# An audio tower on one core: router weight and expert bias moved behind the second expert layer, summed on GpSimd; the outer norm turned in the head bank; taps loaded once

### What does this kernel compute?

```python
w_eff = cos(phases) * w_real - sin(phases) * w_imag       # [64, 64, 16]
h = conv1d(x, w_eff)                                      # 'VALID': 235 positions
g = layernorm(h)                                          # the outer norm
for i in range(2):                                        # one step from a zero state
    xn = layernorm(g) * ln_w[i] + ln_b[i]
    xs, gate = split(xn @ in_w[i] + in_b[i])
    xc = silu(xs * conv_w[i, -1] + conv_b[i])
    dt_r, Bm, Cm = split(xc @ xproj_w[i])
    dt = softplus(dt_r @ dtproj_w[i] + dtproj_b[i])
    y = (dt * xc * sum(Bm * Cm) + D_param[i] * xc) * silu(gate)
    g = y @ out_w[i] + out_b[i] + g
h = h + g
f = layernorm(h)
cw = probabilities of the best two of softmax(f @ gate_w + gate_b), else 0
h = h + sum_e cw[e] * (gelu(f @ W1[e] + b1[e]) @ W2[e] + b2[e])
```

### Which lines change?

Each expert's output now goes to YB by itself (`start=True`), VectorE adds the expert's bias and multiplies by the router's weight in one operation on 128x472 (`scale`, four buffers), and GpSimd adds the eight results and the residual (`yadd`). The bias matmul, the split copies of the router's weights that it needed, the product on the GELU's output and the last addition on VectorE are gone. The weights are turned in YB and copied to SBUF by ScalarE; their rows are loaded once per partition half. The outer norm is turned in HEAD, copied by ScalarE, and added to the first layer's output on VectorE, where small matmuls added it before. The taps are loaded on 64 partitions, and not twice on 128; their phases are one row that TensorE spreads, and GpSimd multiplies the sine part. The orders of calls on all engines are new, with explicit loads of ScalarE's tables and 157 `keep_warm` matmuls in place of 165. A generality for chunks of unequal size came in, which leaves all sizes as they were.

```diff
         @block.tensor
             def project_out(l, c):
                 pe.wait_ge(u1_ready[l], 2 * c + 2)
                 for h in range(2):
-                    mm = pe.matmul(RING[l][0][rows(h), 0:W], ow[:, l, :], dt[l][:, half(h)],
-                                   start=True, stop=(l == 1))
-                if l == 0:
-                    pe.wait_ge(hn0_ready, c + 1)
-                    for n in range(NB):
-                        mm = pe.matmul(RING[0][0][rows(n % 2), cols(n // 2)], hn0[:, n * D:(n + 1) * D],
-                                       ident[0:U, 0:U], start=False, stop=(n >= NB - 2))
+                    mm = pe.matmul(RING[l][0][rows(h), 0:width(c)], ow[:, l, :], dt[l][:, half(h, c)], start=True, stop=True)
                 mm.then_inc(o_done[l], 1)
 
+            def turn_hn(c):
+                pe.wait_ge(hn0_ready, c + 1)
+                pe.wait_ge(al_ready[0], c + 1)
+                for g in range(size(c)):
+                    mm = pe.transpose(HEAD[:, cols(g)], hn0[:, g * 128:(g + 1) * 128], ident[0:U, 0:U])
+                mm.then_inc(hnt_done, 1)
...
             def expert_weights(c):
-                if first(c):
-                    pe.wait_ge(cwq_padded, 1)
                 pe.wait_ge(cw_ready, c + 1)
-                for g in range(G):
-                    mm = pe.transpose(HID[1][0:5 * EP, cols(g)],
-                                      cwq[:, g, :, :].rearrange("u s m -> u (s m)"), ident[0:U, 0:U])
+                reuse(pe, scaled, E * c)
+                if not isinstance(c, int) or c > 1:
+                    pe.wait_ge(acc_ready, c - 1)
+                for g in range(size(c)):
+                    mm = pe.transpose(YB[0:EP, cols(g)],
+                                      cwt[:, 2 * g:2 * g + 2, :].rearrange("u n e -> u (n e)"), ident[0:U, 0:U])
                 mm.then_inc(cwT_done, 1)
-
-            def expert_bias(c):
-                pe.wait_ge(cwH_ready, c + 1)
-                reuse(pe, acc_ready, c)
-                pe.matmul(YB[:, 0:W], b2r[:, :], cwH[:, :], start=True, stop=False).then_inc(b2_done, 1)
...
             def expert_out(e, c):
+                if e == 0:
+                    pe.wait_ge(cwT_ready, c + 1)
+                else:
+                    pe.wait_ge(scaled, E * c + e)
+                if e == TOKENS_AT:
+                    reuse(pe, acc_ready, c)
+                pe.wait_ge(gelu_done, 2 * E * c + 2 * e + 2)
                 for p in range(2):
-                    pe.wait_ge(prod_ready, 2 * E * c + 2 * e + p + 1)
-                    mm = pe.matmul(YB[rows(p), 0:W], w2s[:, e, :], gl[e % NGL][:, half(p)],
-                                   start=False, stop=(e == E - 1))
+                    mm = pe.matmul(YB[rows(p), 0:width(c)], w2s[:, e, :], gl[e % NGL][:, half(p, c)], start=True, stop=True)
                 mm.then_inc(y_done, 1)
 
             def tokens(c):
-                pe.wait_ge(yh_ready, c + 1)
-                for g in range(G):
+                pe.wait_ge(added, E * (c + 1))
+                if not isinstance(c, int) or c + 1 < NCH:
+                    pe.wait_ge(scaled, E * (c + 1) + TOKENS_AT)
+                for g in range(size(c)):
                     mm = pe.transpose(YB[0:U, g * 128:(g + 1) * 128], yh[:, cols(g)], ident[:, :])
                 mm.then_inc(tok_done, 1)
...
         @block.vector
+            def first_out(c):
+                dve.wait_ge(o_done[0], c + 1)
+                dve.wait_ge(h0n_ready, c + 1)
+                reuse(dve, ln_d[1], c)
+                reuse(dve, hc_ready, c)
+                w = width(c)
+                dve.scalar_tensor_tensor(h1[:, 0:w], RING[0][0][:, 0:w], obc[:, 0:1], h0n[:, 0:w], ALU.add, ALU.add)\
+                    .then_inc(h1_ready, 1)
...
-            def product(e, c):
-                dve.wait_ge(gelu_done, 2 * E * c + 2 * e + 2)
-                dve.wait_ge(cwb_in[e], 16 * (c + 1))
-                dve.tensor_tensor(both(gl[e % NGL]), both(gl[e % NGL]), cwb[:, e, :, :], ALU.mult).then_inc(prod_ready, 2)
-
-            def expert_sum(c):
-                dve.wait_ge(y_done, E * (c + 1))
-                dve.wait_ge(h2d_in, 16 * (c + 1))
-                reuse(dve, tok_done, c)
-                dve.tensor_tensor(yh[:, :], YB[:, 0:W], h2d[:, :], ALU.add).then_inc(yh_ready, 1)
+            def scale(e, c):
+                w = width(c)
+                dve.wait_ge(y_done, E * c + e + 1)
+                dve.wait_ge(cwb_in[e // 2], 32 * (c + 1))
+                if e >= NYS or not first(c):
+                    dve.wait_ge(added, E * c + e - NYS + 1)
+                dve.scalar_tensor_tensor(ys[e % NYS][:, 0:w], YB[:, 0:w], b2c[:, e:e + 1], cwb[:, e, 0:w], ALU.add, ALU.mult)\
+                    .then_inc(scaled, 1)
...
         @block.gpsimd
+            def sine_weights():
+                pool.wait_ge(sin_ready, 1)
+                pool.wait_ge(imag_in, 16 * len(imag_loads))
+                for h in range(2):
+                    pool.tensor_tensor(wk2[:, h * KH:(h + 1) * KH, :], by_tap(wi_s, h), angle(1, h), ALU.mult)\
+                        .then_inc(sines_ready, 1)
+
+            def yadd(e, c):
+                w = width(c)
+                src, dst = (h2d if e == 0 else ya), (yh if e == E - 1 else ya)
+                pool.wait_ge(scaled, E * c + e + 1)
+                if e == 0:
+                    pool.wait_ge(h2d_in, 16 * (c + 1))
+                    reuse(pool, added, E * c)
+                else:
+                    pool.wait_ge(added, E * c + e)
+                if e == E - 1:
+                    reuse(pool, tok_done, c)
+                pool.tensor_tensor(dst[:, 0:w], ys[e % NYS][:, 0:w], src[:, 0:w], ALU.add)\
+                    .then_inc(added, 1)
...
         @block.scalar
-            def first_out(c):
-                act.wait_ge(o_done[0], c + 1)
-                reuse(act, ln_d[1], c)
-                reuse(act, hc_ready, c)
-                act.activation(h1[:, :], RING[0][0][:, 0:W], ACT.Identity, bias=obc[:, 0:1]).then_inc(h1_ready, 1)
+            def hn_copy(c):
+                act.wait_ge(hnt_done, c + 1)
+                reuse(act, h1_ready, c)
+                act.copy(h0n[:, 0:width(c)], HEAD[:, 0:width(c)]).then_inc(h0n_ready, 1)
+
+            def weight_rows(c):
+                act.wait_ge(cwT_done, c + 1)
+                reuse(act, cw_rows_in, 16 * c)
+                act.copy(cwT[:, 0:width(c)], YB[0:EP, 0:width(c)]).then_inc(cwT_ready, 1)
```

More of the change, by code:

```diff
@@ L41, in audio_tower @@
     G = 4
-    NCH = B // G
+    SIZES = [G] * (B // G)
+    STARTS = [c * G for c in range(len(SIZES))]
+    SHIFT = 0
+    NCH = len(SIZES)
+    TOKENS_AT = 4
     UI = S // 2
@@ L291, in rows, with size, start, width @@
             return slice(p * D, (p + 1) * D)
[L293 to L297, removed]
+        def size(c):
+            return SIZES[c] if isinstance(c, int) else G
+        def start(c):
+            return STARTS[c] if isinstance(c, int) else c * G + SHIFT
+        def width(c):
+            return size(c) * U
+        def both(a, c):
+            return a[:, :].rearrange("d (h w) -> d h w", h=2)[:, :, 0:width(c)]
+        def half(p, c):
+            return slice(p * W, p * W + width(c))
+        def pair(b, c):
+            return b[:, :, 0:width(c)]
         def cols(g):
@@ L308, in audio_tower, with angle, by_tap @@
         block = ctx.enter_context(nc.Block())
[L310 to L318, removed]
+        def angle(n, h):
+            return cs[:, n, h * KH:(h + 1) * KH].rearrange("o (k a) -> o k a", a=1).broadcast_to([COUT, KH, CIN])
+        def by_tap(w, h):
+            return w.rearrange("o (i k) -> o k i", k=K)[:, h * KH:(h + 1) * KH, :]
+        real_loads = [(wr_s, w_real.rearrange("o i k -> o (i k)"))]
+        imag_loads = [(wi_s, w_imag.rearrange("o i k -> o (i k)"))]
         layer_loads = [
@@ new lines, in cw_in @@
+            def cw_in(q, c):
+                landed, free = held(16 * (c + 1)), held(E * (c - 1) + 2 * q + 2) if not first(c) else 0
+                if q == 0:
+                    sp.wait_ge(cw_rows_in, landed)
+                reuse(sp, scaled, free)
+                for p in range(2):
+                    sp.dma_start(cwb[rows(p), 2 * q:2 * q + 2, 0:width(c)],
+                                 cw_rows[p, bass.ds(c, 1), 2 * q:2 * q + 2, 0:width(c)].broadcast_to([D, 2, width(c)]))\
+                        .then_inc(cwb_in[q], 16)
@@ L750, in _ @@
-            ln_rows(2, 15)
+            yadd(6, 13)
+            yadd(7, 13)
+            yadd(0, 14)
+            yadd(1, 14)
+            yadd(2, 14)
+            ln_rows(2, 15)
+            yadd(3, 14)
+            yadd(4, 14)
+            yadd(5, 14)
+            yadd(6, 14)
+            yadd(7, 14)
+            yadd(0, 15)
+            yadd(1, 15)
+            yadd(2, 15)
+            yadd(3, 15)
+            yadd(4, 15)
+            yadd(5, 15)
+            yadd(6, 15)
+            yadd(7, 15)
@@ L1049, in _ @@
-            gelu(0, 7)
```

(149 more changed lines are left out.)

2269 lines of the change are left out of this document (1086 added, 1183 removed).

### What did one profiled run look like?

The page is one execution under the profiler, slowest core; times in us unless marked ns, Lnnn a source line. Parts: engine busy times, 40 slices in busy tenths (PEclk is TensorE's granted clock), DMA queues, the critical chain, the costliest instruction groups (busy, mean ns, idle before and its releaser), DMA issues. The chain is left out here.

```text
span 768.4 us, 12485 instructions
## 1 busy us (share of the span) xinstructions
PE 718.1 (93%) x4267; PEld 431.2 (56%) x4267; DVE 542.0 (71%) x948; ACT 466.5 (61%) x574; POOL 257.8 (34%) x167
## 2 busy tenths in 40 slices
PE   6988999999999999999999999989899999989897
PEld 5765756464656555555646565554555555445463
DVE  3334748877786878777776877784888867787573
ACT  1045476767677575757666675666567676766442
POOL 1115424242434444433341434340534434242200
PEclk8899999999999999999999999999899999999999
DMA  4200026061432515160605234160350725060733
GB/s 99 65 14 1 27 54 190 0 197 59 133 123 78 178 54 200 38 215 13 239 33 171 80 96 147 36 194 27 95 162 20 218 84 163 17 226 2 227 127 116
DMA packets 60031, 81.04 MB, mean 105 GB/s; under 512 B 5530, under 2 KB 59726, under 8 KB 59982
## 3 DMA queue, kind: packets, MB, share of 16 engines
q1 hardware_dynamic: 59534, 79.88, 33.7%
q10 hardware_dynamic: 448, 0.53, 0.3%
HBM read 68.33 MB, written 4.33 MB: 95 GB/s over the span
## 5 line engine op out<-in xcount | busy, mean ns | idle before, releaser
L849 ACT ACTIVATE gl<-hid,vcol 128x944 f32<-128x944 f32 x128 | 134.2, 1048 | 96.1 <-PE hid L2186 72.7
L1545 DVE TENSOR_TENSOR gl<-gl,cwb 128x944 f32<-128x944 f32 x128 | 148.9, 1179 | 46.6 <-DMA cwb<-cw_rows 30.0
L2194 PE MATMUL ysum<-gl,w2s 128*64 128x472 f32 x512 | 125.0, 585 | 2.4 <-DVE gl L1545 2.3
L609 POOL TENSOR_TENSOR lnr<-lnve,nhalf 118x8 f32<-118x8 f32 x48 | 95.2, 1995 | 84.4 <-DVE lnve L1407 53.2
L619 POOL TENSOR_TENSOR u<-xc,u 128x944 f32<-128x944 f32 x32 | 73.0, 2296 | 123.8 <-ACT u L808 123.8
L624 POOL TENSOR_TENSOR bcl<-bcp,bch 128x472 fp32r<-128x472 f32 x32 | 41.2, 1298 | 141.7 <-ACT bch L837 141.7
L2186 PE MATMUL hid<-ah,w1h 64*128 64x472 f32 x256 | 67.0, 474 | 7.4 <-ACT gl L849 3.9
L614 POOL TENSOR_TENSOR lnr<-lnve,nhalf 118x8 f32<-118x8 f32 x16 | 27.2, 1701 | 118.3 <-DVE lnve L1413 118.3
L2194 PEld LDWEIGHTS ysum<-gl,w2s 128*64 128x64 f32 x512 | 29.3, 137 | 51.2 <-issue 37.6
L2129 PE MATMUL ring<-xc,wdt 128*128 128x472 f32 x128 | 57.4, 576 | 0.0
L2123 PE MATMUL ring<-xc,xpw 128*64 128x472 f32 x256 | 55.5, 566 | 0.1
(11 more groups left out here) (176 smaller groups left out, 1422.8 us busy)
## 6 DMA issues: line engine op xcount, KB each, us to landing
cwb<-cw_rows SPq DMA_DIRECT2D x128, 472.0 KB, 7.1
xs<-in_x_dram SPq DMA_DIRECT2D x16, 250.0 KB
cfd<-cf SPq DMA_DIRECT2D x16, 236.0 KB, 2.3
h2d<-h SPq DMA_DIRECT2D x16, 236.0 KB, 2.8
out_dram<-acc SPq DMA_DIRECT2D x16, 234.0 KB
w1f<-in_L_ffn_W_dram SPq DMA_DIRECT2D x2, 256.0 KB
cw_rows<-cwT SPq DMA_DIRECT2D x16, 29.5 KB, 1.6
wr_s<-in_L_tok_w_real_dram SPq DMA_DIRECT2D x1, 256.0 KB, 3.5
```

The costliest lines, as they stand in the source:

```text
L609: pool.tensor_tensor(lnr[:, i, :], lnve[:, i, :], nhalf[:, :], ALU.pow).then_inc(ln_r[i], 1)
L849: act.activation(both(gl[e % NGL]), hid[:, :, 0:W], ACT.Gelu, bias=b1c[:, e:e + 1]).then_inc(gelu_done, 2)
L1545: dve.tensor_tensor(both(gl[e % NGL]), both(gl[e % NGL]), cwb[:, e, :, :], ALU.mult).then_inc(prod_ready, 2)
L2194: mm = pe.matmul(YB[rows(p), 0:W], w2s[:, e, :], gl[e % NGL][:, half(p)], start=False, stop=(e == E - 1))
```

### What were the times without the change?

| | |
|---|---|
| median of three runs | 768.16 us |
| the profiled execution's own time | 770.24 us |
| its span | 768.4 us |
| TensorE (PE) busy | 718.1 us (93%) |
| VectorE (DVE) busy | 542.0 us (71%) |
| ScalarE (ACT) busy | 466.5 us (61%) |
| GpSimd (POOL) busy | 257.8 us (34%) |
| one GpSimd operation on 128x472 (`states_lo`, L624) | 1298 ns |
| one GpSimd power on 118x8 (L609) | 1995 ns |
| mean granted TensorE clock | 0.982 of full speed |

### Faster or slower?

Run time went down by 4.2%.

The changed kernel takes 736.75 us (median of four runs, 732.42 to 741.21) against 768.21 us; the ratio is 0.9584, with a 95% interval of 0.9515 to 0.9654.

What follows compares the result with a forecast made beforehand. TensorE, busy 192.94 of 200 us in the middle, was taken to set the pace: 768 less 13 (TensorE work), 2.5 (start) and 1 (warm-up) makes 752 us, 8 times in 10 between 738 and 768.

Steps and rivals of the forecast that it cites:

- TensorE sets the pace, VectorE has time to spare and lies off the path: Middle of the run: only TensorE work taken away counts; VectorE's some 60 us less work lies off the path.
- Thirteen us of TensorE work removed count in full: TensorE: 5.8 us from the outer norm and 7.1 us from the bias matmul, taken as 13 us off the run.
- the bias matmul: Matmul that opens the experts' sum with the weighted biases: its removal was priced at 7.1 us of TensorE.
- The price of the norm's matmuls: First layer's output: eight small matmuls, 15.7 us, give way to four transposes per chunk, 9.9 us; gain 5.8 us.
- The narrower weight transposes: Turning of the router's weights on TensorE: the transposes keep their 118 moving columns, so they gain nothing.
- Taps that come sooner: Start, where TensorE waits 5.4 us for the taps: half the bytes and split arithmetic bring them 2 to 3 us sooner.
- Eight warm-up matmuls fewer, about 1 us: TensorE's warm-up matmuls: eight fewer of them were claimed to be worth about 1 us.
- the last expert's way to its tokens: End: a 1.3 us GpSimd addition replaces a VectorE one, behind a shorter VectorE step; about even.
- The strongest way to the other side: Experts' output bank, held until VectorE's scaling, which waits for GpSimd: 0.25 us per expert, 32 us back, kernel at 784 us.

Runs made afterwards that it cites:

- the new start alone: Kernel before, with only the taps loaded once on 64 partitions, phases spread by TensorE, sine part on GpSimd, x turned ahead of the taps: 761.88 us against 770.04 us.

### Why was the prediction right in direction and wrong in size?

**The main cause.** The largest part of the gain came because VectorE's step for each expert became short, 705 ns in place of 1179 ns, and VectorE 75 us less busy. In the kernel before, TensorE waited 1.55 us in each turn of 42.1 us of the loop over the chunks, nearly all of it for VectorE. With nothing changed but VectorE's product over half of the columns (the other half left unweighted), the kernel took 757.29 us in place of 770.04 us, a turn took 40.4 us, the very turn of the changed kernel, and the waits for VectorE in three turns fell from 4.5 to 0.3 us. With VectorE work added to the changed kernel, so that its busy time was 536.7 us, near the 542.0 us of before, the kernel took 762.34 us, a turn took 41.6 us, and of 31.5 us gained 6.9 us were left.

Cut at the copies of the first and the last convolution's output, the traces (one profiled execution of each kernel) show where each part lies, in us:

| kernel | start, to the first copy | middle, from first to last copy | end, behind the last copy |
|---|---|---|---|
| before | 27.5 | 606.1 | 134.8 |
| changed | 19.0 | 593.2 | 127.0 |
| before, with the new start alone | 18.5 | 606.1 | 139.6 |
| before, with half of VectorE's product | 27.7 | 591.9 | 135.1 |
| changed, with VectorE work added | 18.8 | 609.6 | 128.3 |

The middle gave 13.0 of the 29.2 us by which the first two traces differ, and half of VectorE's product alone gives as much; VectorE work added to the changed kernel takes all of it back and leaves the start and the end nearly as they are. (The trace with the new start alone is of a run of 766.12 us, 4.2 us above that kernel's median.) A rival within this is GpSimd, whose power on a norm's statistics also became shorter, 1995 ns before, 1770 ns with the halved product and 1667 ns in the changed kernel. It cannot be the whole of it: with the VectorE work added it kept 1672 ns, and the turn grew all the same.

**"TensorE sets the pace, VectorE has time to spare and lies off the path": this step failed.** The prediction read TensorE's 192.94 busy us of 200 us as a limit and VectorE's 45 us without work as slack. But the 7 us that TensorE was not busy were not noise. VectorE takes its calls in one fixed order, and a product of 1.2 us that stands ahead of a norm or of a layer's step delays what TensorE needs next, however idle VectorE is later. The waits by name said so: in three turns 2.9 us for the scaled norm, 1.3 us and 0.3 us for the layer's steps. This term was put at nothing; it was worth 13 us.

**"Thirteen us of TensorE work removed count in full": this step failed as a sum.** TensorE's busy time did fall, by 17.4 us over the run. But the bias matmul, priced at its 7.1 us of busy time, gave nothing measurable when it alone was left out (769.23 us against 770.04 us): it has 48 rows and started in the same moment as the hidden layer's matmuls, and without it TensorE was busy only 0.14 us less per turn. The price of the norm's matmuls was right as a duration: 15.7 us against 9.6 us for the turned norm, 6.1 us where 5.8 us were forecast. The narrower weight transposes gained nothing, as forecast: 265 ns each before and 264 ns after, 9.2 and 9.1 us. Some of such time counts once VectorE is relieved: with the new start, the halved product and about 0.4 us of TensorE cut per turn, a turn fell from 40.5 to 40.0 us, while the whole run moved by 2.6 us between medians whose intervals overlap. Which part the norm has in the changed kernel is not measured; its middle, with both terms gone, is no shorter than that of the kernel before with the halved product.

**The start: the mechanism was right, the size was not.** Taps that come sooner were priced at 2 to 3 us, the author's estimate; the new start alone took the kernel from 770.04 to 761.88 us, 8.2 us. In the changed kernel the taps came 4.2 us sooner, but the work behind them also shrank: x was turned before the taps came, and the convolution's first nine matmuls ran at a granted clock of 1.00 in place of 0.50. Before, TensorE had stood without work for 5.38 us, and these nine took 3.89 us; after the change they stood behind a gap of 0.79 us and took 2.22 us, 1.67 us less. The prediction had nothing for this.

**"Eight warm-up matmuls fewer, about 1 us": right as a count, but not in place.** There are 157 in place of 165, but behind the last convolution 51 in place of 74, and 15 more ahead of the loop. The 1 us was the author's estimate; behind the last convolution a warm-up matmul takes 0.3 us of TensorE (22.8 us for 74). For the end of the run the prediction had, beside these, only the last expert's way to its tokens, about even. The end became 7.8 us shorter, and its warm-up matmuls take 7.8 us less of TensorE (15.0 us in place of 22.8 us). That the one makes the other is likely and not shown: the new order of calls and the new way of the router's weights lie in the same stretch, and no run puts the warm-up matmuls back.

**The strongest way to the other side came in part.** Each expert's output holds the one output bank until VectorE has scaled it, and this was to cost 0.25 us for each of 128 experts, 32 us. Over the whole run TensorE waited 17.3 us for scalings, in ten waits of up to 3.7 us:

```profile
PE ysum L2321 <- DVE ys L1687: 17.3, 10, 3.7
```

Before, the same matmuls waited 2.3 us for VectorE's product. In three turns of the loop it was 0.7 us in all, so nearly all of it lies outside these turns, and the gains are larger. The additions on GpSimd took 1.2 us each and 53% of the span was busy there.

**What stays open.** The start and VectorE's relief together gave 24.6 us, and 26.4 us with about 0.4 us of TensorE per turn cut as well, of 31.5 us. By the traces the last 5 us lie in the end of the run: it takes 132.5 and 132.1 us in the traces of these two runs, and 127.0 us in the changed kernel. In seven traces of the kernel before and of what was built on it the end takes 132.1 to 139.6 us, in four of the changed kernel and of what was built on it 123.7 to 128.3 us. Besides the fewer warm-up matmuls, two causes were guessed and tried in the changed kernel, and both fell: undoing the alternating order of the matmuls that spread the state sums (739.14 us), and putting the first hidden layer of two chunks back behind the router's weights, which also saved three of ScalarE's table loads (735.88 us).

### What carries over to other kernels?

An engine that is 96% busy is not yet the limit: ask what its last 4% wait for, by name and in the stage that repeats, because a queue with a fixed order that is three quarters busy can hold it up: here VectorE, busy 95.64 of 126.29 us, held TensorE up by 4.5 us in three turns. Take work off that queue first; work taken off the busier engine showed here only with that done (a turn of 40.0 us in place of 40.5 us), and the busy time of a matmul that ran beside another was no price (7.1 us, and 0.8 us between the medians without it). At the start of a kernel, look at the clock of the work behind a gap as well as at the gap: here nine matmuls took 3.89 us at 0.50 behind 5.38 us without work, and 2.22 us at 1.00 behind 0.79 us. And price the start, the middle and the end of a run apart: a quarter of this gain lies in the end, where 1 us at most was forecast.

### What did the runs show of the hardware?

The outer norm's small matmuls, which write the two halves of the output partitions in turn, ran side by side in the kernel before: eight that alternate took 15.7 us over the run, every second one of them 15.5 us, and four that alternate 9.2 us. In one chunk the eight took 0.98 us and every second one of them 0.97 us; before, then with every second one:

```profile
337.49 0.98 PE L2147 MATMUL ring<-ident,hn 118*64 118x118 f32 x16
337.08 0.97 PE L2147 MATMUL ring<-ident,hn 118*64 118x118 f32 x8
```

VectorE's product of two operands in SBUF was at times far longer than its usual time: the added 128x350 product took 507 ns at the shortest, 515 ns in the median and 2445 ns at the longest; the longest began 0.14 us after the start of a GpSimd operation of 2.20 us. Of the 128 products, the 28 that overlapped no GpSimd operation took 508 to 519 ns, and the 24 that took longer all overlapped one; no run takes these operations away, so that they made it longer is not shown. The scaling, which reads one operand from PSUM, kept to 693 to 711 ns in all 128 cases. The move from the product on two SBUF operands (1119 ns at the shortest, 3127 ns at the longest, 1179 ns in the mean) to the scaling out of PSUM (705 ns in the mean) thus also brought VectorE's mean time close to its shortest.
